# Attention block: the mask's term added to the scores by TensorE instead of VectorE

## The edit

The term (mask - 1) * 1e6 is split in three fp32r parts (high, middle, low) by GpSimd once, at the start, and put in DRAM; per group the three rows of 512 columns are loaded to the first three partitions of each of the four row tiles. A matmul with weights of ones (3 rows x 128) adds their sum to every row of `score[h]`, accumulating on the score matmuls. The four VectorE adds of each slot, the broadcast loads and GpSimd's pass over them go. To make room, `norm_b_rep`, `rep_rows` and the splitting buffers lie in tiles that are not yet used then.

```diff
-        mask_row = [sb(f"mask_row{i}", [P, GB, P]) for i in (0, 1)]
+        mask_parts = [sb(f"mask_parts{i}", [P, GT], F32R) for i in (0, 1)]
+        mask_dram = nc.dram_tensor("mask_parts_dram", [3, SEQS, P], F32)
+        ones = sb("ones", [P, P], F32R)
...
-            def load_mask_row(g):
-                if g >= 2:
-                    sp.wait_ge(mask_added, HPT * KT * (g - 1))
-                sp.dma_start(mask_row[g % 2][:, :, :], mask[GB * g:GB * (g + 1), :].partition_broadcast(P)).then_inc(mask_in[g % 2], 16)
+            def load_mask_parts(g):
+                if g == 1:
+                    sp.wait_ge(mask_put, 16)
+                else:
+                    sp.wait_ge(score_done, KT * (g - 1))
+                for h in range(HPT):
+                    sp.dma_start(mask_parts[g % 2][HD * h:HD * h + 3, :].bitcast(F32),
+                                 mask_dram[:, GB * g:GB * (g + 1), :].rearrange("i b n -> i (b n)")).then_inc(mask_in[g % 2], 16)
...
-                        last = mm(score[h][:, cols], q_T[rows, cols], k_T[rows, cols], start=True, stop=True,
-                                  tile_position=(HD * h, 0))
+                        mm(score[h][:, cols], q_T[rows, cols], k_T[rows, cols], start=(b == 0), stop=False,
+                           tile_position=(HD * h, 0), skip_group_check=True)
+                g = s // KT
+                if s == 0:
+                    pe.wait_ge(mask_first, 64)
+                elif s % KT == 0:
+                    pe.wait_ge(mask_in[g % 2], 64 * ((g + 1) // 2))
+                for h in range(HPT):
+                    rows = slice(HD * h, HD * h + 3)
+                    last = mm(score[h][:, :], ones[rows, :], mask_parts[g % 2][rows, :], start=False, stop=True,
+                              tile_position=(HD * h, 0), skip_group_check=True)
                 last.then_inc(score_done, 1)
...
-            def mask_rows(g):
-                pool.wait_ge(mask_in[g % 2], 16 * (g // 2 + 1))
-                nc.gpsimd.tensor_scalar(mask_row[g % 2][:, :, :], mask_row[g % 2][:, :, :], -1.0, MASKED, ALU.add, ALU.mult).then_inc(mask_row_done, 1)
+            def split_mask():
+                rows = slice(C_MASK, C_MASK + SEQS)
+                term, rest = mask_terms[rows, 0, :], mask_terms[rows, 1, :]
+                hi, mid, lo = (mask_split[rows, i, :] for i in range(3))
+                pool.wait_ge(rstd1_done, GB)
+                pool.wait_ge(vec_in, 8 * 16)
+                nc.gpsimd.tensor_scalar(term, vec_rows[rows, :], -1.0, MASKED, ALU.add, ALU.mult).then_inc(mask_step, 1)
...
+                nc.gpsimd.dma_start(mask_dram[:, :, :].rearrange("i s n -> s i n"), mask_split[rows, :, :].bitcast(F32)).then_inc(mask_put, 16)
+                pool.wait_ge(mask_put, 16)
+                for h in range(HPT):
+                    nc.gpsimd.dma_start(mask_parts[0][HD * h:HD * h + 3, :].bitcast(F32),
+                                        mask_dram[:, 0:GB, :].rearrange("i b n -> i (b n)")).then_inc(mask_first, 16)
...
             def maxima(s, h):
                 g = s // KT
                 if h == 0:
-                    ve.wait_ge(mask_row_done, g + 1)
                     ve.wait_ge(score_done, s + 1)
-                V.tensor_tensor(score[h][:, :], score[h][:, :], mask_row[g % 2][:, :, :].rearrange("p b n -> p (b n)"),
-                                ALU.add).then_inc(mask_added, 1)
-                ve.wait_ge(mask_added, HPT * s + h + 1)
                 V.tensor_reduce(neg_max[:, s % 2, h * GB:(h + 1) * GB], score[h][:, :].rearrange("p (b n) -> p b n", b=GB),
                                 axis=AX_X, op=ALU.max, negate=True).then_inc(max_done, 1)
```

More of the change, by code:

```diff
@@ L68, in cond_attention @@
         ident_mod = sb("ident_mod", [P, HD])
-        rep_rows = sb("rep_rows", [P, P])
         minus_half = sb("minus_half", [P, GB])
@@ L72, in cond_attention @@
         C_NW, C_NB, C_QB, C_KB, C_SW, C_SB, C_EB, C_MASK = 0, 4, 8, 12, 16, 20, 24, 32
-        norm_b_rep = sb("norm_b_rep", [P, KT, HD])
         q_bias = sb("q_bias", [P, KT])
@@ L120, in cond_attention @@
         vec_rows = yT[0:64, 0:P]
+        norm_b_rep = yT[:, 3 * P:4 * P].rearrange("p (k j) -> p k j", j=HD)
+        rep_rows = probs[2][:, 0:P]
+        mask_terms = probs[0][:, 0:2 * P].rearrange("p (i n) -> p i n", n=P)
+        mask_split = probs[1][:, 0:3 * P].bitcast(F32R).rearrange("p (i n) -> p i n", n=P)
         cond_half = yT[:, P:P + ET * SEQS].rearrange("p (k s) -> p k s", s=SEQS)
@@ L147, in cond_attention @@
         v_done, v_added, v_masked = sem("v_done"), sem("v_added"), sem("v_masked")
-        mask_row_done = sem("mask_row_done")
-        score_done, mask_added, max_done, exp_done = (sem(n) for n in ("score_done", "mask_added", "max_done", "exp_done"))
+        mask_step, mask_put, mask_first = sem("mask_step"), sem("mask_put"), sem("mask_first")
+        score_done, max_done, exp_done = (sem(n) for n in ("score_done", "max_done", "exp_done"))
         probs_turned, probsT_done, av_done, yT_kept, y_turned, rsum_done, y_done = (sem(n) for n in ("probs_turned", "probsT_done", "av_done", "yT_kept", "y_turned", "rsum_done", "y_done"))
@@ L199, in _ @@
                 load_x(m)
-            load_mask_row(0)
             sp.dma_start(v_bias[:, :], v_b.partition_broadcast(P)).then_inc(rows_in, 16)
@@ L208, in _ @@
             load_w("o")
-            load_mask_row(1)
             sp.wait_ge(w_split, 3)
@@ L225, in _ @@
                     load_x(s + 9)
-                if s % KT == 1 and 2 <= s // KT + 1 < G:
-                    load_mask_row(s // KT + 1)
+                if s % KT == 1 and s // KT + 1 < G:
+                    load_mask_parts(s // KT + 1)
                 if GB <= s - 3 < SEQS:
@@ L376, in _ @@
             pe.wait_ge(bias_kept, 3)
+            pe.wait_ge(consts_done, 5)
             def embed_parts(half):
@@ L612, in mask_v @@
                 nc.gpsimd.tensor_tensor(mine, mine, mask_tab[:, m:m + 1].broadcast_to([P, D]), ALU.mult).then_inc(v_masked, 1)
-            def mask_rows(g):
-                pool.wait_ge(mask_in[g % 2], 16 * (g // 2 + 1))
-                nc.gpsimd.tensor_scalar(mask_row[g % 2][:, :, :], mask_row[g % 2][:, :, :], -1.0, MASKED, ALU.add, ALU.mult).then_inc(mask_row_done, 1)
+            def split_mask():
[5 more added lines that the diff above has]
+                nc.gpsimd.tensor_scalar(term, vec_rows[rows, :], -1.0, MASKED, ALU.add, ALU.mult).then_inc(mask_step, 1)
+                pool.wait_ge(mask_step, 1)
+                nc.gpsimd.tensor_copy(hi, term).then_inc(mask_step, 1)
+                pool.wait_ge(mask_step, 2)
+                nc.gpsimd.tensor_tensor(rest, term, hi.bitcast(F32), ALU.subtract).then_inc(mask_step, 1)
+                pool.wait_ge(mask_step, 3)
+                nc.gpsimd.tensor_copy(mid, rest).then_inc(mask_step, 1)
+                pool.wait_ge(mask_step, 4)
+                nc.gpsimd.tensor_tensor(lo, rest, mid.bitcast(F32), ALU.subtract).then_inc(mask_step, 1)
+                pool.wait_ge(mask_step, 5)
+                nc.gpsimd.dma_start(mask_dram[:, :, :].rearrange("i s n -> s i n"), mask_split[rows, :, :].bitcast(F32)).then_inc(mask_put, 16)
[3 more added lines that the diff above has]
+                                        mask_dram[:, 0:GB, :].rearrange("i b n -> i (b n)")).then_inc(mask_first, 16)
             def bias_res(n):
@@ L632, in _ @@
             power(0, GB, var1, var1_done, rstd1, rstd1_done)
-            mask_rows(0)
+            split_mask()
             power(GB, 1, var1, var1_done, rstd1, rstd1_done)
@@ L647, in _ @@
                     bias_res(s - 5)
-                if s % KT == 2 and s // KT + 1 < G:
-                    mask_rows(s // KT + 1)
                 if s % KT == 0 and 1 <= s // KT:
@@ L700, in maxima @@
             def maxima(s, h):
-                g = s // KT
                 if h == 0:
-                    ve.wait_ge(mask_row_done, g + 1)
                     ve.wait_ge(score_done, s + 1)
-                V.tensor_tensor(score[h][:, :], score[h][:, :], mask_row[g % 2][:, :, :].rearrange("p b n -> p (b n)"),
-                                ALU.add).then_inc(mask_added, 1)
-                ve.wait_ge(mask_added, HPT * s + h + 1)
                 V.tensor_reduce(neg_max[:, s % 2, h * GB:(h + 1) * GB], score[h][:, :].rearrange("p (b n) -> p b n", b=GB),
@@ L785, in _ @@
             V.tensor_copy(mask_tab[:, :], vec_cols[:, C_MASK:C_MASK + SEQS]).then_inc(consts_done, 1)
+            V.tensor_scalar(ones[:, :], ident[:, :], 0.0, 1.0, ALU.mult, ALU.add).then_inc(consts_done, 1)
             for m in range(GB):
```

## What the kernel has to compute

```python
xn = layer_norm(x, norm_w, norm_b)
q = (xn @ q_w + q_b).reshape(B, T, H, -1)
k = (xn @ k_w + k_b).reshape(B, T, H, -1)
att = jnp.einsum('bnhl,bmhl->bnmh', q, k)
att = att + (1.0 - src_mask.reshape(B, 1, T, 1)) * -1000000.0    # the mask's term
att = jax.nn.softmax(att, axis=2)
v = ((xn @ v_w + v_b) * src_mask[:, :, None]).reshape(B, T, H, -1)
y = jnp.einsum('bnmh,bmhl->bnhl', att, v).reshape(B, T, D)
scale, shift = jnp.split((silu(emb) @ emb_w + emb_b)[:, None, :], 2, axis=2)
h = layer_norm(y, sb_norm_w, sb_norm_b) * (1.0 + scale) + shift
out = x + silu(h) @ out_w + out_b
```

## The kernel as it stood

| what | value |
|---|---|
| time, median of 3 (lowest, highest) | 590.4 us (589.65, 592.17) |
| profiled execution, its own time / its span | 590.55 us / 588.7 us |
| TensorE granted clock, mean | 0.997 |
| busy: TensorE / VectorE / ScalarE / GpSimd | 554.9 / 474.6 / 347.3 / 153.9 us |
| chain that ended last, TensorE's share | 91% |

### Profiler output for the unedited kernel

One profiled execution on the slowest core, in us unless ns is written; L12 is line 12 of the kernel. 1 busy time (PEld: TensorE's weight loads), 2 busy tenths in 40 slices (PEclk: granted clock), 3 DMA queues, 4 the chain that ended last, 5 costly groups with the idle time before them and its releaser, 6 DMA issues.

```text
span 588.7 us, 12223 instructions
## 1 busy us (share of the span) xinstructions
PE 554.9 (94%) x4579; PEld 438.2 (74%) x4579; DVE 474.6 (81%) x1048; ACT 347.3 (59%) x1301; POOL 153.9 (26%) x147
## 2 busy tenths in 40 slices
PE   2998989899999999999999999999999999998676
PEld 2676766678787887887888887888877887887454
DVE  5676788888888888988888888988888877888694
ACT  2716576666566656766565656765665656677521
POOL 1031101113333321333333222323333212312235
PEclk9999999999999999999999999999999999999999
DMA  8740321010110211121111211121111100011113
GB/s 245 270 157 19 134 75 62 19 37 19 55 55 20 73 55 55 45 65 55 55 34 41 72 55 56 37 72 55 38 37 55 37 24 33 19 55 37 54 37 107
DMA packets 19867, 37.13 MB, mean 63 GB/s; under 512 B 2049, under 2 KB 2113, under 8 KB 19809
## 3 DMA queue, kind: packets, MB, share of 16 engines
q1 hardware_dynamic: 19696, 36.31, 18.8%
q10 hardware_dynamic: 112, 0.03, 0.0%
HBM read 27.95 MB, written 8.39 MB: 62 GB/s over the span
## 4 chain that ended last, share of the span: by engine, by line
PE 91%; DVE 3%; ACT 3%; DMA 1%; POOL 1%; issue 1%; ACTq 0%
PE bank_b L245 30%; PE bank_a L245 29%; PE bank_t L311 10%; PE score L303 6%; PE bank_y L322 5%; PE bank_t L282 3%; PE bank_y L329 2%; PE bank_y L282 2%; DMA yT<-in_mask_BxS_ff_dram 1%; ACT probs L506 1%; PE bank_a L382 1%; PE bank_t L245 1%; POOL res L620 1%; POOL zT_lo L624 1%; PE bank_y L245 0%
## 5 line engine op out<-in xcount | busy, mean ns | idle before, releaser
L506 ACT ACTIVATE probs<-score,neg_max 128x128 f32<-128x128 f32 x512 | 180.0, 377 | 8.5 <-DVE neg_max L709 8.5
L506 ACT ACTIVATION_READ_ACCUMULATOR probs<-score,neg_max 128x1 f32 x512 | 111.6, 218 | 0.0
L607 POOL TENSOR_TENSOR rstd<-var,minus_half 128x1 f32<-128x1 f32 (+1 forms) x37 | 24.7, 667 | 260.6 <-DVE var L682 207.2
L709 DVE TENSOR_REDUCE neg_max<-score 128x4 f32<-128x512 f32 x128 | 88.5, 692 | 4.4
L706 DVE TENSOR_TENSOR score<-score,mask_row 128x512 f32<-128x512 f32 x128 | 88.5, 691 | 2.0 <-PE score L303 2.0
L311 PE MATMUL bank_t<-ident,probs 128*128 128x128 f32 x512 | 79.1, 277 | 8.7 <-ACT probs L506 6.6
L311 PEld LDWEIGHTS bank_t<-ident,probs 128*128 128x128 f32 x512 | 60.1, 140 | 28.4 <-DVE probsT L714 10.4
L612 POOL TENSOR_TENSOR v<-v,mask_tab 128x512 f32<-128x512 f32 x32 | 42.1, 1315 | 124.4 <-DVE v L698 124.4
L714 DVE COPY probsT<-bank_t 128x512 f32<-128x512 f32 x64 | 44.2, 690 | 28.7 <-PE bank_t L311 28.7
L524 ACT ACTIVATE hT_hi<-late 128x512 fp32r<-128x512 f32 x30 | 19.0, 632 | 76.2 <-DVE late L753 76.2
L512 ACT ACTIVATE probsT<-bank_t 128x512 f32<-128x512 f32 x64 | 37.9, 593 | 35.6 <-PE bank_t L311 35.6
(11 more groups left out here) (151 smaller groups left out, 1147.5 us busy)
## 6 DMA issues: line engine op xcount, KB each, us to landing
z<-in_x_dram SPq DMA_DIRECT2D x32, 256.0 KB, 2.7
res<-in_x_dram SPq DMA_DIRECT2D x32, 256.0 KB, 2.9
out_dram<-res SPq DMA_DIRECT2D x32, 256.0 KB, 2.0
late<-in_L_cond_emb_w_dram SPq DMA_DIRECT2D x2, 2048.0 KB, 7.7
mask_row<-in_mask_BxS_ff_dram SPq DMA_DIRECT2D x8, 256.0 KB, 3.8
y<-in_L_cond_q_w_dram SPq DMA_DIRECT2D x4, 256.0 KB, 7.9
v<-in_L_cond_k_w_dram SPq DMA_DIRECT2D x4, 256.0 KB, 6.9
late<-in_L_cond_v_w_dram SPq DMA_DIRECT2D x4, 256.0 KB, 7.5
```

What stands on the lines that cost most here:

```text
L506: last = act_fn(probs[h][:, cols], score[h][:, cols], ACT.Exp, bias=neg_max[:, s % 2, c:c + 1], accum_out=exp_sum[:, s % 2, c:c + 1])
L709: V.tensor_reduce(neg_max[:, s % 2, h * GB:(h + 1) * GB], score[h][:, :].rearrange("p (b n) -> p b n", b=GB), axis=AX_X, op=ALU.max, negat ...
```

## Forecast, written ahead of the run

The prediction took TensorE to bound the kernel: 590.4 us before, plus 15 for the mask matmuls (0.45 to 0.5 us a slot, times 32), minus 2.5 gained at end and start, gives 603 us, 8 times in 10 between 596 and 617.

## Timing with the edit

Change in run time: +1.2%.

The changed kernel takes 598.14 us (597.42 to 598.65, four runs) beside 591.02 us (589.65 to 592.17) for the kernel before on the same chip: ratio 1.0121, 95% interval [1.0094, 1.0147], 7.1 us slower. The profiled execution took 597.42 us and its span is 595.6 us; TensorE's mean granted clock is 0.994.

A forecast was written before the change was run, and what follows sets the result against it.

The forecast's parts named there:

- TensorE sets the time in the loop, so VectorE's freed time is worth nothing there: Loop: TensorE has work in 240.00 of 240.00 us; removing VectorE's 128 adds, 88.5 us in all, frees a non-limiting engine.
- TensorE's waits that another engine ends: Whole span: TensorE's waits ended by other engines were taken as a few microseconds.
- the way to a faster kernel that the prediction named: Matmuls hide almost wholly (1.6 us); earlier maxima remove short waits and tail adds, about 4 us: 588 us; over 0.5% faster 0.05.
- The row tiles overlap: Each slot's four mask matmuls overlap on TensorE: 0.23 us for columns plus three starts about 0.06 us apart.
- Changing between forms costs extra: TensorE, each slot: changing between forms for the mask matmuls adds 0.05 to 0.1 us.
- If the tiles did not overlap, 618 us: Each slot's four matmuls in a row take 0.94 us, adding 30 us in all: 590.4 + 30 - 2.5 = 618 us.
- The end gains 2 us and the start 0.5: After the last slot's scores, removing four adds (some 2.7 us) gains 2 us, limited by ScalarE; the first slot gains 0.5.
- The split of the mask, its store and its reload cost nothing: Start: these are first needed when the first scores are done, at about 35.5 us, so nothing was counted.

## Review

### Why the prediction had the direction right and the size too high

The prediction was 603 us, between 596 and 617. Measured were 598.1 us beside 591.0 before, 7.1 us slower where 12.6 were forecast. That is inside the range, near its lower end, and in part because two errors went against each other: the new matmuls were put at twice their cost, and the gains counted against them came out of the median only in small part.

**TensorE sets the time in the loop, so VectorE's freed time is worth nothing there: right.** With the adds left out of the kernel before in 31 of the 32 slots it took 590.77 us beside 590.36, ratio 0.9996 [0.9984, 1.0008]. With the adds left out everywhere thirty slots took 492.81 us, with them 492.96. VectorE's busy time in the changed kernel fell by 86.5 us (474.6 to 388.1), and not one of these microseconds was on the path in those thirty slots. One reading was off: TensorE's waits that another engine ends, taken as a few microseconds over the whole span, add up to 20.6 us. Only 7.1 of them lie between 36 and 520 us, and these are 7.1 us in the changed kernel and in the kernel without adds as well. So the way to a faster kernel that the prediction named, earlier maxima that remove short waits of TensorE, did not come about in the loop.

**The main cause: four mask matmuls a slot on an engine without slack.** With these matmuls alone taken out of the changed kernel it took 590.78 us instead of 598.14. The difference, 7.4 us, is the whole of the slowdown. It agrees with the chain of waits, which has 0.24 us of them in every slot (32 x 0.24 = 7.7), and with thirty slots of the two traces, 499.90 us with these matmuls and 492.80 without.

**The row tiles overlap: right, and by more than the sum allowed. This is the step that missed.** The sum took 0.23 us for the columns, three further starts "a weight load apart" at 0.06 us, and 0.05 to 0.1 for changing between forms: 0.45 to 0.5 us a slot, 15 us. Measured are 0.24 a slot, 7.4 us: the columns of one matmul and next to nothing else. The 0.06 came from transposes on the whole array, where each load and pass follows the one before. In separate row tiles the loads run side by side: the four together last 0.21 us where one lasts 0.187, so the starts are about 8 ns apart; the four matmuls last 0.50 us where one lasts 0.476, again about 8 ns. The Trainium skill, "TensorE: Matmul & The Clock Gate", section "The mechanism", gives about 4 ns from one tile's start to the next. This trace has about twice that, and the measurement decides. The row to read was the scores themselves: their 32 weight loads last 0.98 us together in the changed kernel, (0.98 - 0.187) / 31 = 26 ns apart, not 60.

**Changing between forms costs extra: wrong.** The scores before the new matmuls already use the four row tiles, and the transposes behind them take 0.59 us with the new matmuls and without them; a bundle of the same transposes inside whole-array work takes 0.44. The 0.15 us between the two was already paid. With the mask matmuls on the whole array it was paid one step earlier (0.44 us behind them). The Trainium skill, "TensorEngine Tiling (Array Packing)", section "Key Properties", says that changing the tiling mode drains the engine. The trace agrees in that 0.15 us are added at this change; the new matmuls bring no further one.

**If the tiles did not overlap, 618 us: the condition was right.** With the mask's matmuls on the whole array the kernel took 621.2 us, and the four cost 0.98 us a slot where the prediction had put 0.94.

**The end gains 2 us and the start 0.5: the end's gain stands in the traces and hardly in the median, the start's in neither.** The first slot gave nothing: the thirty slots that begin with it are only 0.15 us shorter without the adds. At the end the four adds were 2.6 us of the chain. Without them ScalarE's copies and exponentials set the pace, and the last weighing (the product of the probabilities and `v`) starts 1.46 us sooner after the scores of the second last slot (27.30 us instead of 28.76). From those scores to its end the changed kernel took 59.0 us, the kernel before 61.3, but the granted clock was lower in the second (0.85 against 1.00 in the ten microseconds around the last weighing), so not all of these 2.3 us are the adds'. In the median of whole runs the gain is hardly seen: without any adds 590.24 us beside 590.36, ratio 0.9983 [0.9964, 1.0001]. What the traces show there is TensorE's clock, in a part where the engine works in pieces with waits between them. The kernel without adds and the changed kernel without mask matmuls have the same tail; from the scores of the second last slot to the end it took 58.7 us in the one and 62.2 in the other. Busy time by stretch, first of the kernel without adds, then of the one without mask matmuls, each in the same stretches after those scores (the granted clock, PEclk, stands before the DMA share):

```profile
core 0: us, PE busy (x) PEld busy (x) DVE busy (x) ACT busy (x) POOL busy (x), PEclk, DMA share, GB/s
526.98:540.48 13.50, 13.50 (x129) 10.90 (x129) 8.65 (x21) 9.79 (x40) 2.54 (x2) 1.00 0.12 40
540.48:550.48 10.00, 7.51 (x96) 5.98 (x97) 7.83 (x19) 8.29 (x37) 2.50 (x2) 1.00 0.15 54
550.48:560.48 10.00, 6.25 (x61) 4.57 (x59) 5.92 (x22) 2.83 (x5) 3.24 (x3) 1.00 0.16 52
560.48:570.48 10.00, 6.56 (x29) 5.26 (x30) 10.00 (x25) 4.38 (x7) 4.26 (x4) 0.83 0.15 55
```
```profile
527.07:540.57 13.50, 13.50 (x128) 10.90 (x130) 8.66 (x21) 9.79 (x40) 2.54 (x2) 1.00 0.12 40
540.57:550.57 10.00, 7.81 (x91) 6.49 (x92) 7.16 (x16) 8.29 (x37) 2.50 (x2) 0.83 0.16 54
550.57:560.57 10.00, 6.79 (x57) 5.27 (x56) 4.85 (x13) 2.83 (x5) 2.49 (x2) 0.77 0.16 52
560.57:570.57 10.00, 6.47 (x31) 4.91 (x30) 8.41 (x27) 2.45 (x4) 2.29 (x2) 0.84 0.16 52
```

The clock falls in one stretch of the first and in all three of the second (and in the ten microseconds behind them it was 0.87 against 1.00), after a first stretch in which both ran at 1.00 and were busy throughout. The two differ by 3.5 us at the end, more than the adds are worth. The difference lies in TensorE's pieces around the last weighing, here of the kernel without mask matmuls:

```profile
555.47 1.47 PE bank_y L335 x32
558.73 3.41 PE bank_a L253 x8
```

The weighing took 1.11 us in the other kernel, and eight products at 0.234 us each are 1.87.

The mean clock of whole executions hints at why the gain is lost in the median. It was 0.997 in 22 of 35 executions of kernels that have the last slot's adds, in 6 of 20 of kernels with neither adds nor mask matmuls, and in none of the changed kernel's four. Among executions at 0.997 the median was 590.3 us for the kernel before (16 of them) and 587.5 without any adds (3 of them). So a shorter last slot may make the lower clock more frequent. No run was made to test that, and the executions are few: it is not shown.

**The split of the mask, its store and its reload cost nothing: right.** The profile of the changed kernel has its first scores at 36.70 us instead of 34.45, which looks like their price. With all of them kept and only the matmuls gone the first scores started at 34.27 us, and the whole kernel took 590.78 us beside 590.24 without any adds. Most of the late start is the first projection, twelve products in 4.45 us where the kernel before needed 2.92. The first eight of them follow each other every 0.43 us, the last every 0.23: the granted clock was 0.52 between 20.2 and 23.5 us, the lower of its two levels (1.2 GHz), and rose to the higher (2.4 GHz) behind that. Chain, then the stretch (its clock is the number before the DMA share), both of the changed kernel:

```profile
19.23 1.05 PE score L367 x8
20.28 4.45 PE bank_a L253 x12
```
```profile
18.00:24.00 6.00, 4.89 (x22) 3.96 (x19) 5.31 (x10) 6.00 (x12) 2.06 (x4) 0.72 0.86 313
```

TensorE had stood still for 1.1 us just before 19.23, waiting for ScalarE. The kernel with its mask matmuls on the whole array had a longer wait at the same place (1.8 us) and a granted clock of 1.00 in this stretch, so that wait alone doesn't decide it; what does was not settled. The start varies without the change as well: with the adds left out of 31 slots and the start of the kernel before, the first scores came at 35.64 us.

### What to carry to other kernels

Work moved to an engine that has no slack cost its full chain time, however much it freed on one that has slack: 7.4 us for 86.5 us of VectorE's. Price row-tiled matmuls by row-tiled rows of the same kernel: four of them side by side cost the time of one (0.24 us), the same four on the whole array 0.98 a slot. Before an end or a start is credited to a change, compare the granted clock there between traces of kernels that are alike in it.

### What the runs showed of the hardware

- Four matmuls of 512 columns in four row tiles, into four banks, put 0.24 us on the chain; a single 128x512 product takes 0.234. The other three are almost free.
- A matmul bundle that follows row-tiled work and uses the whole array pays about 0.15 us once (0.59 instead of 0.44 us for four transposes), the same behind 1.10 us of row-tiled work and behind 1.34.
- Near the end, where TensorE worked with pauses, its mean granted clock was 1.00 in one execution and 0.77 to 0.83 in another with the same work at the end; these two ends differ by 3.5 us, half of what the change costs.
